# LSTM with residual: h in fp32 kept in the output tile, y made there in place and in pairs for the first 22 steps

### Which function is being tuned?

```python
xz = jnp.einsum('ntd,dk->ntk', x, Wx) + b          # x: (32, 128, 512), Wx: (512, 2048)
def step(carry, xz_t):
    prev_h, prev_c = carry
    z = xz_t + prev_h @ Wh                          # Wh: (512, 2048)
    ai, af, ao, ag = jnp.split(z, 4, axis=1)
    next_c = sigmoid(af) * prev_c + sigmoid(ai) * tanh(ag)
    next_h = sigmoid(ao) * jnp.tanh(next_c)
    return (next_h, next_c), next_h
_, hs = jax.lax.scan(step, (cond_1024, 0), swapaxes(xz, 0, 1))
y = x + swapaxes(hs, 0, 1)
```

### What was edited?

The tile `hT` is gone. The fp32 h of step t is written into the row of the ring `y` where y of that step will stand, the matmuls of the fp32 steps read it there, and y = h·unscale + x is computed in place. The wait for the store that frees the row moves from y to h. `Y1` is 22: in steps 2, 4, ... 22 VectorE makes y of the two steps before (in one instruction of 256 columns from steps 6 and 7 on, in two of 128 for steps 0 to 5), and from step 22 on y of the step itself as before.

```diff
+    Y1 = TS - 4                                    # TS = 26
-        hT = sb("hT", [P, KC * B])
+        def h_of(t):
+            return y[:, t % YS, :]
...
-                    mm = product_kc(t, hT, w32[1], 0, kc)
+                    mm = product_kc(t, h_of(t - 1), w32[1], 0, kc)
...
             def h_and_rest(t):
-                nc.vector.tensor_tensor(hT[:, :], tanhcT[:, :], oT[:, :], ALU.mult).then_inc(hT_ready, 1)
+                if t % C == 0 and t >= YS:
+                    dve.wait_ge(stored[t % YS // C], 16 * (t // YS))
+                nc.vector.tensor_tensor(h_of(t), tanhcT[:, :], oT[:, :], ALU.mult).then_inc(hT_ready, 1)
...
-            def output(t, unscale):
-                u = t % YS
-                if u % C == 0 and t >= YS:
-                    dve.wait_ge(stored[u // C], 16 * (t // YS))
+            def output(t):
                 dve.wait_ge(hT_ready, t + 1)
...
-                    nc.vector.scalar_tensor_tensor(out=y[:, u, :], in0=hT[:, :], scalar=unscale,
+                    nc.vector.scalar_tensor_tensor(out=h_of(t), in0=h_of(t), scalar=h_unscale_of(t),
                                                    in1=x_all[:, t * XC:(t + 1) * XC], op0=ALU.mult,
                                                    op1=ALU.add).then_inc(y_ready, 1)
+            def pair_output(t):
+                if t < NF or t + 1 < NA <= t + 2:
+                    output(t)
+                    output(t + 1)
+                else:
+                    dve.wait_ge(hT_ready, t + 2)
+                    both = y[:, t % YS:t % YS + C, :].rearrange("p t c -> p (t c)")
+                    nc.vector.scalar_tensor_tensor(out=both, in0=both, scalar=h_unscale_of(t),
+                                                   in1=x_all[:, t * XC:(t + C) * XC], op0=ALU.mult,
+                                                   op1=ALU.add).then_inc(y_ready, C)
...
-                if t + 1 < T:
-                    output(t, h_unscale[r] if scaled else 1.0)
+                if 0 < t <= Y1 and t % C == 0:
+                    pair_output(t - C)
+                if Y1 <= t < T - 1:
+                    output(t)
                 (after_even if t % C == 0 else after_odd)(t // C)
```

More of the change, by code:

```diff
@@ L271, in _ @@
                 if n == 0:
-                    sp.dma_start(hT[:, :], h0T).then_inc(h0_loaded, 16)
+                    sp.dma_start(h_of(-1), h0T).then_inc(h0_loaded, 16)
             for n in range(NX):
@@ L824, in h_by_halves @@
                     turn(t, 1)
-                    times_o(t, 0, hT, hT_half)
+                    times_o(t, 0, h_of(t), hT_half)
                     turn_o(1)
                     last_output(0)
-                    times_o(t, 1, hT, hT_ready)
+                    times_o(t, 1, h_of(t), hT_ready)
                     last_output(1)
@@ L845, in h_and_rest, with h_unscale_of @@
             def h_and_rest(t):
-                nc.vector.tensor_tensor(hT[:, :], tanhcT[:, :], oT[:, :], ALU.mult).then_inc(hT_ready, 1)
+                if t % C == 0 and t >= YS:
+                    dve.wait_ge(stored[t % YS // C], 16 * (t // YS))
+                nc.vector.tensor_tensor(h_of(t), tanhcT[:, :], oT[:, :], ALU.mult).then_inc(hT_ready, 1)
                 dve.wait_ge(hi_ready, 2 * (t - N32 + 2))
                 dve.wait_ge(hT_ready, t + 1)
-                nc.vector.tensor_tensor(hT_lo[:, :], hT[:, :], hT_hi[:, :], ALU.subtract).then_inc(lo_ready, 1)
+                nc.vector.tensor_tensor(hT_lo[:, :], h_of(t), hT_hi[:, :], ALU.subtract).then_inc(lo_ready, 1)
             def turn_o(k):
                 nc.vector.transpose(oT[:, halves[k]], ifo[:, k, 2 * HH:3 * HH]).then_inc(oT_ready, 1)
-            def output(t, unscale):
-                u = t % YS
-                if u % C == 0 and t >= YS:
-                    dve.wait_ge(stored[u // C], 16 * (t // YS))
+            def h_unscale_of(t):
+                return h_unscale[0 if t + 1 < NA else 1] if t + 1 >= N32 else 1.0
+            def output(t):
                 dve.wait_ge(hT_ready, t + 1)
                 if t < NF:
-                    nc.vector.scalar_tensor_tensor(out=y[:, u, :].rearrange("p (k b) -> p k b", k=KC),
-                                                   in0=hT[:, :].rearrange("p (k b) -> p k b", k=KC), scalar=unscale,
+                    h_by_kc = h_of(t).rearrange("p (k b) -> p k b", k=KC)
+                    nc.vector.scalar_tensor_tensor(out=h_by_kc, in0=h_by_kc, scalar=h_unscale_of(t),
                                                    in1=x_by_kc[:, :, t, :], op0=ALU.mult,
@@ L876, in last_output @@
                 first = (T - 1) * XC
-                nc.vector.tensor_tensor(y[:, (T - 1) % YS, s], hT[:, s], x_all[:, first + s.start:first + s.stop],
+                last_h = h_of(T - 1)[:, s]
+                nc.vector.tensor_tensor(last_h, last_h, x_all[:, first + s.start:first + s.stop],
                                         ALU.add).then_inc(y_ready, 1)
@@ L993, in _ @@
             for t in range(T):
-                r = 0 if t + 1 < NA else 1
                 scaled = N32 <= t + 1 < T
```

### What does the profiler show before the change?

The page is one execution under the profiler, slowest core; times in us unless marked ns, Lnnn a source line. Parts: engine busy times, 40 slices in busy tenths (PEclk is TensorE's granted clock), DMA queues, the critical chain, the costliest instruction groups (busy, mean ns, idle before and its releaser), DMA issues.

```text
span 658.5 us, 37241 instructions
## 1 busy us (share of the span) xinstructions
PE 651.9 (99%) x16124; PEld 430.1 (65%) x16124; DVE 535.1 (81%) x2444; ACT 421.2 (64%) x1469; POOL 4.5 (1%) x8
## 2 busy tenths in 40 slices
PE   8999999999999999999999999999999999999997
PEld 3334444447767777677677676776776767767786
DVE  4988888898888878878878888888888887887765
ACT  3777887756656656656566566666665665666653
POOL 0010000000000000000000000000000000000000
PEclk9999999999999999999999999999999999999999
DMA  9970000000000000000000000000000000000000
GB/s 347 410 295 18 10 18 19 10 18 20 12 20 20 12 19 21 11 20 20 18 13 21 19 12 20 20 11 21 19 12 19 21 11 20 20 13 19 21 19 20
DMA packets 14612, 27.88 MB, mean 42 GB/s; under 512 B 1776, under 2 KB 11376, under 8 KB 13552
## 3 DMA queue, kind: packets, MB, share of 16 engines
q1 hardware_dynamic: 13392, 24.45, 10.0%
q10 hardware_dynamic: 1056, 1.05, 0.5%
HBM read 17.10 MB, written 8.39 MB: 39 GB/s over the span
## 4 chain that ended last, share of the span: by engine, by line
PE 96%; DVE 2%; ACT 1%; DMA 1%; issue 0%; SPq 0%; DVEq 0%; ACTq 0%
PE z L291 55%; PE z L372 34%; PE z L307 4%; PE z L299 3%; PE z L453 1%; DMA x_all<-in_x 1%; DVE c L783 0%; ACT x_abs L629 0%; DVE c L774 0%; DVE ig L778 0%; DVE cT L787 0%; DVE oT L852 0%; DVE hT_hi L843 0%; ACT ifo L514 0%; ACT ifo L535 0%
## 5 line engine op out<-in xcount | busy, mean ns | idle before, releaser
L514 ACT ACTIVATE ifo<-z 128x128 f32<-128x128 f32 x244 | 68.7, 282 | 171.6 <-PE z L291 171.4
L372 PE MATMUL z<-wh,wx 128*32 128x256 f16 x4800 | 148.3, 273 | 0.0
L291 PE MATMUL z<-wh_hi,hT_hi 128*32 128x512 f16 x1856 | 140.5, 379 | 0.4 <-DVE hT_hi L843 0.3
L291 PE MATMUL z<-wh_lo,hT_hi 128*32 128x512 f16 x1856 | 140.3, 379 | 0.0
L372 PEld LDWEIGHTS z<-wh,wx 128*32 128x32 f16 x4800 | 128.4, 97 | 13.3
L291 PE MATMUL z<-wh_hi,hT_lo 128*32 128x512 f16 x1856 | 120.2, 379 | 0.0
L774 DVE TENSOR_TENSOR c<-ifo,c 128x64 f32<-128x64 f32 x256 | 57.5, 225 | 76.9 <-ACT ifo L514 72.1
L372 PE MATMUL z<-wx_hi,wx 128*32 128x256 f16 x2400 | 111.3, 273 | 0.0
L528 ACT ACTIVATE tanhcT<-cT 128x64 f32<-128x64 f32 x256 | 65.7, 257 | 36.1 <-DVE cT L787 31.2
L291 PEld LDWEIGHTS z<-wh_lo,hT_hi 128*32 128x32 f16 x1856 | 49.7, 97 | 50.5
L291 PEld LDWEIGHTS z<-wh_hi,hT_lo 128*32 128x32 f16 x1856 | 49.7, 97 | 50.5
(11 more groups left out here) (99 smaller groups left out, 823.8 us busy)
## 6 DMA issues: line engine op xcount, KB each, us to landing
out_y<-y SPq DMA_DIRECT2D x63, 128.0 KB, 1.9
x_all<-in_xT SPq DMA_DIRECT2D x15, 512.0 KB, 16.1
wh<-in_wh SPq DMA_DIRECT2D x4, 1024.0 KB, 16.3
wx<-in_wx SPq DMA_DIRECT2D x3, 1024.0 KB, 9.5
wx<-in_wx ACTq DMA_DIRECT2D x2, 512.0 KB, 5.2
x_all<-in_x SPq DMA_DIRECT2D x1, 288.0 KB, 4.0
bias_raw<-in_bias SPq DMA_DIRECT2D x1, 256.0 KB, 3.1
x_all<-in_xT SPq DMA_DIRECT2D x1, 128.0 KB, 19.2
```

Of the source, the lines that this page charges most:

```text
L291: mm = pe.matmul(z_row(t, j), stationary[:, cols + kc * B:cols + (kc + 1) * B], moving[:, kc * W + j * G:kc * W + (j + 1) * G], start=Fals ...
L372: mm = pe.matmul(z_quarter(t, part, j), a[:, first + i * B:first + (i + 1) * B], b(i, j), start=False, stop=True, skip_group_check=True)
L514: nc.scalar.activation(ifo[:, k, 0:2 * HH], zk[:, 0:2 * HH], ACT.Sigmoid, scale=unscale).then_inc(if_ready, 1)
```

### What were the times without the change?

| what | value |
|---|---|
| time, median of 3 runs | 660.34 us (660.14 to 660.66) |
| time of the profiled execution | 660.32 us |
| span of the profiled execution | 658.5 us |
| TensorE (PE) busy | 651.9 us, 99% of the span |
| VectorE (DVE) busy | 535.1 us, 81% |
| ScalarE (ACT) busy | 421.2 us, 64% |
| share of the chain that ended last | PE 96%, DVE 2%, ACT 1%, DMA 1% |
| granted TensorE clock | 1.0 of full speed |

### Did it help?

New time over old: 1.0036, so close to no change.

The changed kernel takes 662.54 us (median of 5 runs, 662.46 to 663.64), the kernel before 660.32 us (660.14 to 660.66) on the same chip: a ratio of 1.0036, with a 95% interval of 1.0025 to 1.0047. It is slower by about 2.2 us, where 0.1 us less was forecast.

What follows compares the result with a forecast made beforehand. TensorE was taken to set the time; small early gains where hidden gaps close and a one-time loss of 0 to 0.2 us at step 22 summed to about -0.1 us, giving 660.2 us, range 659.1 to 661.4.

Steps and rivals of the forecast that it cites:

- TensorE sets the time: Whole run: TensorE waited once, 0.3 us; VectorE's rearranged work counts only where hT_hi or hT_lo is late or hidden gaps close.
- The pairs save 1.7 us of VectorE: Steps 6 to 21: eight joined pairs save 1.7 us of VectorE, nearly all expected to become its idle time.
- Step 22, with two y more: Step 22: three y instead of one, about 0.48 us more before step 23; TensorE loses 0 to 0.2 us once.
- The early steps: Early steps: they may give back a few tenths of a us where hidden gaps close.
- From step 22 on the order is as before, but for the store wait: From step 22: store wait stands before h instead of y; VectorE's slack takes a few hundredths of a us without delay.
- A slower end by about 0.03 us in each of 105 steps: From step 22: moved wait or h in the ring delays hT_hi, giving about 663.5 us; slower by over 0.2%: chance 0.13.

### Why was the prediction wrong?

The main cause is VectorE's instruction count. VectorE pauses at every 128th instruction of its queue, by about 0.3 us where nothing else covers it. The change took one wait instruction out of each pair of steps, and so moved such pauses in front of hT_hi, the part of h that TensorE takes first, in five steps. Moving the store's wait from y to h in the kernel before, alone, made it 662.83 us against 660.53; adding twelve empty wait instructions at its start, alone, made it 662.68 us; and the changed kernel, with empty waits put in so that its instructions were numbered as before, took 660.28 us. In the changed kernel's trace five steps between 24 and 120 lose 0.30, 0.22, 0.30, 0.20 and 0.04 us, and the other 92 lose nothing.

Point by point:

- TensorE sets the time, and VectorE counts only where hT_hi is late or hidden gaps are touched: right. The gaps were hidden in a busy share of 99%, and only the weight loads' waits showed them.
- The pairs save 1.7 us of VectorE, which become idle time: right; VectorE's busy time fell by 1.5 us, and a pair took 479 ns where 476 was assumed.
- Step 22, with two y more, costs 0 to 0.2 us: right; 0.19 us net of what step 23 gave back, and 0.18 us with the numbering restored.
- The early steps may give back a few tenths: not so; the part up to step 22 was 0.35 us behind, which is no more than it differs from one execution to another.
- "From step 22 on the order is as before, but for the store wait": this is the step that failed. The order was the same and every duration too, and the moved wait delayed nothing where it stands (with h in the ring, no joined pairs and the numbering of before, the kernel took 660.48 us). But at y the wait was the second one and took an instruction of its own, and at h it is the only one and takes none. The prediction put the moved wait at a few hundredths without delay, and looked at no instruction's number; the renumbering cost 1.06 us in the five steps and 0.60 us at the end.
- A slower end by about 0.03 us in each of 105 steps was given as the strongest way: the time that it gives, 663.5 us, was near, but by luck: its mechanism is wrong. The loss is a few pieces of 0.2 to 0.3 us, and it does not come from the ring.

Of the 2.2 us between the two profiled executions, 1.06 us are these steps. At the end, a 128th instruction is also the very last y: the changed kernel idles before it, and the span ends 2.34 us after it, where it was 1.89 us before. VectorE's last rows in the kernel before and, below, in the changed kernel:

```profile
656.15 0.22 DVE L843 TENSOR_TENSOR hT<-tanhcT,oT 128x64 f32<-128x64 f32 x1
656.18 0.81 SPq L283 DMA_DIRECT2D out_y<-y  x2
656.41 0.22 DVE L877 TENSOR_TENSOR y<-hT,x_all 128x64 f32<-128x64 f32 x1
...
657.72 0.22 DVE L848 TENSOR_TENSOR y<-tanhcT,oT 128x64 f32<-128x64 f32 x1
657.76 0.96 SPq L288 DMA_DIRECT2D out_y<-y  x2
658.13 0.23 DVE L898 TENSOR_TENSOR y<-y,x_all 128x64 f32<-128x64 f32 x1 [0.18 <-DVE y L848]
```

From h to y it is 0.41 us here, and it was 0.26 us before; the rest of the 0.60 us, 0.45 us, lies behind, in the last store. The kernel with the wait moved alone has a 128th instruction at the same y and ends 2.67 us after it; the three other kernels have it elsewhere and end 1.89 to 1.90 us after. The traces show what is different there. In the changed kernel and in the one with the wait moved alone, a packet of the instruction queue runs during the last store, and in the other four none does. The queue's row for 655 to 661 us of the changed kernel:

```profile
q14 instruction: 1, 0.01, 0.5%
```

Of the 32 completions of the last two stores, the last two come 1.76 and 1.95 us after the last y in the changed kernel, where the latest of all came at 1.50 us in the kernel before. That the packet held up this part of the store is what this suggests; no run shows it. The 0.35 us up to step 22 differ from execution to execution: in the four experiments this part was from 0.44 us ahead of the kernel before to 0.44 us behind it.

What was shown by runs is that the pause goes with the number of the instruction. That it belongs to the fetching of instructions rests on the number 128, on the size of the instruction packets, and on their times: wherever VectorE paused in the kernel before and in the changed one from step 6 on, an 8.2 KB packet started 0.64 to 0.95 us after the start of the delayed instruction. So the pause is over before that packet starts, and it is no wait for what this packet brings; what VectorE does in the pause stays open. The Trainium skill, "Runtime: NRT & Kernel Launch", section "Instruction fetch mechanics", says that instructions come in blocks of 16 KiB, 256 instructions, and that crossing a block's edge is mostly hidden. For VectorE the edge is here at 128 instructions, and where it falls in front of hT_hi it costs the kernel 0.2 to 0.3 us in the steps named; the measurement decides.

### What carries over to other kernels?

In an unrolled kernel whose steps leave the critical instruction only about a tenth of a microsecond to spare (0.11 us in step 39 here), an instruction more or less, even a satisfied wait, renumbers all that follow. So when an edit that should be neutral costs some tenths of a per cent, subtract the two traces step by step: a loss in a few steps at a regular distance in instructions is not the edit's own. Compare such edits at the same numbering, by padding with empty waits where an engine is idle, and, as in the kernel before, let the count of a step be such that the 128th instructions creep slowly from step to step and stay behind the critical one.

### What did the runs show of the hardware?

- VectorE's pause at a 128th instruction was 0.30 us of idle time before an addition that else starts 0.05 us ahead of the end of the instruction in front of it, and 0.46 us, where 0.10 us is usual, before the second half of hT_hi: about 0.35 us of delay in both. What it cost the time went by the place in the step, counted in VectorE's instructions from the step's first c. In steps 24 to 120 it was 0.30 us at places 4, 8 and 12 (12 is the first half of hT_hi), 0.20 to 0.22 us at places 5 and 9, and at most 0.04 us at places 0 to 3, 6, 7, 10, 11 and from 13 on.
- In all six kernels an 8.2 KB packet of the instruction queue started within 1.5 us of the start of each of VectorE's 128th instructions from number 191 on; where VectorE paused, it started after the pause.
- A satisfied wait counts as an instruction where it does not join another: 24 waits in a row became 12 instructions, and the second wait of y became one. With 9 such instructions added at the start and one in every even step from 24 on, the changed kernel took 660.28 us, no more than the 660.53 us of the kernel before.
- An operation in place took the time of one into another tile: 346 ns for y in both kernels.
